# The last layer normalisation of a mixture-of-depths block split into unpicked and picked rows

## The diff under test

The layer normalisation at the end is done on two sets of rows. Unpicked rows: statistics of X at stage 6, before anything is added (variance times the square of `keep`, which is 2 for them), and X is scaled in place at stages 9 and 10, with a scale of 0 for picked rows (`member`); GpSimd scales 8 of a part's 16 batches in two passes, ScalarE 8. Picked rows: `mix` and `final_rows` make the sum in the gathered layout, its statistics and its scale are taken there, and the scatter carries finished rows. After the additions X is stored at once, in 16 transfers. There are 14 stages, and every engine takes the oldest part first in a step. The products of `wt` with G are joined by products of `keep` with G. The diff, cut to its core:

```diff
-    STAGES = 15
+    STAGES = 14
...
-    return [(p, t - p) for p in reversed(range(PARTS)) if 0 <= t - p < STAGES]
+    return [(p, t - p) for p in range(PARTS) if 0 <= t - p < STAGES]
...
-        a, m = OB * p, OB * p + (OB // 2 if p >= 2 else 0)
-        if m > a:
-            sp.wait_ge(by_dve, OB // 2 * (p - 1))
-            sp.dma_start(dst[:, a:m, :], st.X[:, a:m, :]).then_inc(gone, 16)
-        sp.wait_ge(by_act, sum(OB // 2 if q >= 2 else OB for q in range(p + 1)))
-        sp.dma_start(dst[:, m:a + OB, :], st.X[:, m:a + OB, :]).then_inc(gone, 16)
-    sp.wait_ge(gone, 16 * (PARTS + 2))
+        for half, ready in ((0, ra_sb), (1, rb_sb)):
+            sp.wait_ge(ready, 2 * (p + 1))
+            for g in range(PG):
+                b = OB * p + NB * g + NB // 2 * half
+                sp.dma_start(dst[:, b:b + NB // 2, :], st.X[:, b:b + NB // 2, :]).then_inc(gone, 16)
+    sp.wait_ge(gone, 16 * PARTS * 2 * PG)
...
-    def lower(p):
+    def normal(p):
         done(pool, ga_ps, p)
-        pool.wait_ge(k_sb, 1)
-        b = slice(OB * p, OB * p + OB)
-        nc.gpsimd.tensor_tensor(st.X[:, b, :], st.X[:, b, :],
-                                keep[:, b].unsqueeze(2).to_broadcast([S, OB, D]), ALU.mult).then_inc(xk_sb, 1)
+        pool.wait_ge(zr_sb, 3 * p + 3)
+        b = slice(OB * p, OB * p + NB)
+        nc.gpsimd.tensor_tensor(st.X[:, b, :], st.X[:, b, :], st.RSTD[:, b].unsqueeze(2).to_broadcast([S, NB, D]),
+                                ALU.mult).then_inc(by_pool, 1)
+        pool.wait_ge(by_pool, 2 * p + 1)
+        nc.gpsimd.tensor_tensor(st.X[:, b, :], st.X[:, b, :], st.SHIFT[:, b].unsqueeze(2).to_broadcast([S, NB, D]),
+                                ALU.add).then_inc(by_pool, 1)
...
-    def weigh(p):
-        done(pool, x2_sb, p)
-        done(pool, sel_sb, p)
-        nc.gpsimd.tensor_tensor(xw[:, p], x2[:, p].unsqueeze(2).to_broadcast([R, PG, 2, D]),
-                                wP[:, p].unsqueeze(3).to_broadcast([R, PG, 2, D]), ALU.mult).then_inc(xw_sb, 1)
...
+    def flags():
+        seq(vec.tensor_reduce(member[:], G[:].rearrange("p g (b k) -> p (g b) k", k=K16), AX.X, ALU.add))
+        seq(vec.tensor_tensor(twice[:], keep[:], keep[:], ALU.mult))
+        seq(vec.tensor_reduce(pair[:], w["own"][:].rearrange("p (r e) -> p e r", e=2), AX.X, ALU.add))
+        settle()
+        seq(vec.tensor_scalar(member[:], member[:], -1.0, 1.0, ALU.mult, ALU.add))
+        settle()
+        vec.tensor_tensor(member[:], member[:], keep[:], ALU.mult).then_inc(flag_sb, 1)
+
...
+    def mix(p):
+        done(dve, xk_sb, p)
+        for g in range(PG):
+            last = vec.scalar_tensor_tensor(out=x1[:, p, g], in0=x1[:, p, g], scalar=wk[:, p, g:g + 1], in1=xsel[:, p, g],
+                                            op0=ALU.mult, op1=ALU.add)
+        last.then_inc(z_sb, 1)
+
     def final_rows(p):
         done(dve, h2_ps, p)
-        done(dve, x1_sb, p)
-        vec.tensor_tensor(x2[:, p], ps[:, p, 0, 0:PG * D].rearrange("p (g d) -> p g d", g=PG), x1[:, p], ALU.add).then_inc(x2_sb, 1)
+        done(dve, z_sb, p)
+        for g in range(PG):
+            vec.scalar_tensor_tensor(out=y[:, p, g], in0=ps[:, p, 0, D * g:D * g + D], scalar=wk[:, p, g:g + 1], in1=x1[:, p, g],
+                                     op0=ALU.mult, op1=ALU.add).then_inc(y_sb, 1)
+        for g in range(PG):
+            dve.wait_ge(y_sb, PG * p + g + 1)
+            vec.bn_stats(ys[:, p, g, :], y[:, p, g]).then_inc(ys_sb, 1)
+        done(dve, ys_sb, p, PG)
+        row_variance(dve, vec, yc_sb, lambda k: 8 * p + k, yv_sb, ys[:, p], ym[:, p], yd[:, p], yv[:, p], yw[:, p])
+
+    def final_scale(p):
+        done(dve, yr_sb, p)
+        vec.reciprocal(yd[:, p], yr[:, p]).then_inc(yp_sb, 1)
+        dve.wait_ge(yp_sb, 2 * p + 1)
+        vec.tensor_tensor(yp[:, p], yd[:, p].unsqueeze(2).to_broadcast([R, PG, 2]),
+                          pair[:].unsqueeze(1).to_broadcast([R, PG, 2]), ALU.mult).then_inc(yp_sb, 1)
+        dve.wait_ge(yp_sb, 2 * p + 2)
+        for g in range(PG):
+            for e in range(2):
+                last = vec.tensor_scalar(xw[:, p, g, e], y[:, p, g], ym[:, p, g:g + 1], yp[:, p, g, e:e + 1], ALU.subtract, ALU.mult)
+        last.then_inc(xw_sb, 1)
...
         done(dve, ready, p, 2)
-        done(dve, xk_sb, p)
+        done(dve, by_pool, p, 2)
+        done(dve, by_act, p, NB)
...
-    def statistics(p, half, ready):
-        done(dve, ready, p, 2)
-        for g in range(PG):
-            for k in range(4):
-                b = OB * p + NB * g + 4 * half + k
-                vec.bn_stats(st.STATS[:, b, :], st.X[:, b, :]).then_inc(st_sb, 1)
+    def statistics(p):
+        for b in range(OB * p, OB * p + OB):
+            vec.bn_stats(st.STATS[:, b, :], st.X[:, b, :]).then_inc(st_sb, 1)
 
     def constants(p):
-        dve.wait_ge(st_sb, stats_by[p])
+        done(dve, st_sb, p, OB)
         own = slice(OB * p, OB * p + OB)
-        row_variance(dve, vec, zc_sb, lambda k: 8 * p + k, zv_sb, st.STATS[:, own, :], st.MEAN[:, own],
-                     zd[:, p], zv[:, p], zw[:, p])
+        me, cve, mo, cvo = (st.STATS[:, own, k] for k in (1, 2, 4, 5))
+        seq(vec.tensor_tensor(st.MEAN[:, own], me, mo, ALU.add))
+        seq(vec.tensor_tensor(zd[:, p], me, mo, ALU.subtract))
+        seq(vec.tensor_tensor(zv[:, p], cve, cvo, ALU.add))
+        settle()
+        seq(vec.tensor_tensor(zw[:, p], zd[:, p], zd[:, p], ALU.mult))
+        seq(vec.tensor_scalar(st.MEAN[:, own], st.MEAN[:, own], 0.5, None, ALU.mult))
+        settle()
+        seq(vec.scalar_tensor_tensor(out=zd[:, p], in0=zw[:, p], scalar=D / 4, in1=zv[:, p], op0=ALU.mult, op1=ALU.add))
+        dve.wait_ge(flag_sb, 1)
+        settle()
+        vec.scalar_tensor_tensor(out=zv[:, p], in0=zd[:, p], scalar=1.0 / D, in1=twice[:, own], op0=ALU.mult,
+                                 op1=ALU.mult).then_inc(zv_sb, 1)
 
     def shift(p):
         own = slice(OB * p, OB * p + OB)
-        dve.wait_ge(zs_sb, p + 1)
+        done(dve, zs_sb, p)
         vec.reciprocal(st.RSTD[:, own], zs[:, p]).then_inc(zr_sb, 1)
-        dve.wait_ge(zr_sb, 2 * p + 1)
+        dve.wait_ge(zr_sb, 3 * p + 1)
+        vec.tensor_tensor(st.RSTD[:, own], st.RSTD[:, own], member[:, own], ALU.mult).then_inc(zr_sb, 1)
+        dve.wait_ge(zr_sb, 3 * p + 2)
         vec.scalar_tensor_tensor(out=st.SHIFT[:, own], in0=st.MEAN[:, own], scalar=-1.0, in1=st.RSTD[:, own],
                                  op0=ALU.mult, op1=ALU.mult).then_inc(zr_sb, 1)
 
-    def normal(p):
-        dve.wait_ge(zr_sb, 2 * p + 2)
-        for b in range(OB * p, OB * p + OB // 2):
-            vec.tensor_scalar(st.X[:, b, :], st.X[:, b, :], st.MEAN[:, b:b + 1], st.RSTD[:, b:b + 1],
-                              ALU.subtract, ALU.mult).then_inc(by_dve, 1)
-
...
                 scale_rows(p, x1, std2_sb, rs2_sb, hn2_sb)
+                shift(p)
+            if at == 10:
+                mix(p)
             if at == 11:
                 final_rows(p)
+                final_scale(p)
             if at == 12:
                 add_rows(p, 0, sa_ps, ra_sb)
             if at == 13:
                 add_rows(p, 1, sb_ps, rb_sb)
-            if at == 14:
-                shift(p)
         for p, at in at_stage(t):
             if at == 4:
                 done(dve, v3_ps, p)
                 own_values(p, 3, 0).then_inc(v3_sb, 1)
-            if at == 12:
-                statistics(p, 0, ra_sb)
-                counted += OB // 2
-            if at == 13:
-                statistics(p, 1, rb_sb)
-                counted += OB // 2
-                stats_by[p] = counted
+            if at == 0 and p == 0:
+                flags()
+            if at == 6:
+                statistics(p)
+            if at == 7:
                 constants(p)
-            if at == 14 and p >= 2:
-                normal(p)
...
-    def final_root(p):
-        done(act, zv_sb, p, 4)
-        nc.scalar.activation(zs[:, p], zv[:, p], ACT.Sqrt).then_inc(zs_sb, 1)
-
-    def normal(p):
-        act.wait_ge(zr_sb, 2 * p + 2)
-        for b in range(OB * p + (OB // 2 if p >= 2 else 0), OB * p + OB):
+    def stream_root(p):
+        done(act, zv_sb, p)
+        nc.scalar.activation(zs[:, p], zv[:, p], ACT.Sqrt, bias=tiny[:]).then_inc(zs_sb, 1)
+
+    def normal(p, part):
+        done(act, zr_sb, p, 3)
+        for b in range(OB * p + NB + 4 * part, OB * p + NB + 4 * part + 4):
             nc.scalar.activation(st.X[:, b, :], st.X[:, b, :], ACT.Identity, scale=st.RSTD[:, b:b + 1],
                                  bias=st.SHIFT[:, b:b + 1]).then_inc(by_act, 1)
+
+    def kept_rows(p):
+        done(act, x1_sb, p)
+        for g in range(PG):
+            last = copy(xsel[:, p, g], xsel[:, p, g], scale=wk[:, p, PG + g:PG + g + 1])
+        last.then_inc(xk_sb, 1)
+
+    def final_root(p):
+        done(act, yv_sb, p, 4)
+        nc.scalar.activation(yr[:, p], yv[:, p], ACT.Sqrt).then_inc(yr_sb, 1)
...
```

(57 more changed lines are left out.)

## The program it belongs to

```python
weights = (x @ router_w)[..., 0] + router_b[0]      # b = 64, s = 128
topv, topi = jax.lax.top_k(weights, k)              # k = 16, over the tokens
sel_mask = (weights > topv[:, -1][:, None])         # the kc = 15 picked tokens
sel_idx = jnp.sort(topi[:, :kc], axis=1)
x_sel = x[bidx, sel_idx]                            # then attention among the picked
x1 = x_sel + o
x2 = x1 + jax.nn.gelu(rmsnorm(x1, ln2) @ w1) @ w2
proc = x2 * w_sel[..., None]
out = jnp.zeros_like(x).at[bidx, sel_idx].set(proc)
return out + x * (1.0 - sel_mask)[..., None]
...
x = _layernorm(x + _L1_ffn_ref(x, ...), axis=-1)
```

## The kernel as it stood

| what | value |
|---|---|
| median of 3 runs | 2078.97 us (2077.91 to 2088.59) |
| profiled execution | 2086.16 us, its span 2084.2 us |
| phase_f | from 1931.7 us to the end |
| seven variance operations of one part, VectorE | 1.1 us (2066.32 to 2067.37) |
| scatter of one half, TensorE | 1.1 us at 2036.2, 2.1 us at 2050.4 |
| gelu of one part, ScalarE | 1.1 us for two banks |
| stores of the output | 4 MB in six transfers, issued from 2062.6 us on |
| busy in the stretch 2042 to 2063 | PE 7.4, VectorE 20.3, ScalarE 6.6, GpSimd 1.7 us |
| busy in the stretch 2063 to 2085 | PE 0, VectorE 8.8, ScalarE 12.6, GpSimd 0 us |

### Profiler output for the unedited kernel

The page is one execution under the profiler, slowest core; times in us unless marked ns, Lnnn a source line. Parts: engine busy times, 40 slices in busy tenths (PEclk is TensorE's granted clock), DMA queues, the critical chain, the costliest instruction groups (busy, mean ns, idle before and its releaser), DMA issues. The chain is left out here.

```text
span 2084.2 us, 53238 instructions
## 1 busy us (share of the span) xinstructions
PE 1919.0 (92%) x17968; PEld 1363.1 (65%) x17968; DVE 1378.2 (66%) x3138; ACT 1126.2 (54%) x2453; POOL 809.5 (39%) x808
## 2 busy tenths in 40 slices
PE   7999879999979999999997999998999999998793
PEld 6999746666644444444444775447888888887572
DVE  4777769999834544545545993435777777777646
ACT  4777578888833333333334653334656566655434
POOL 1221168888813333333333440003444444443040
PEclk9999879999989999999998998999999999999676
DMA  4521211111115212112110004763322323221102
GB/s 177 155 40 30 46 46 55 53 54 53 50 42 170 82 42 81 55 67 81 41 81 1 0 2 196 307 278 88 86 83 81 88 75 88 78 86 51 32 3 81
DMA packets 132578, 166.92 MB, mean 80 GB/s; under 512 B 7449, under 2 KB 121369, under 8 KB 122777
## 3 DMA queue, kind: packets, MB, share of 16 engines
q1 hardware_dynamic: 131780, 165.46, 24.3%
q10 hardware_dynamic: 720, 0.46, 0.1%
HBM read 116.85 MB, written 48.78 MB: 79 GB/s over the span
## 5 line engine op out<-in xcount | busy, mean ns | idle before, releaser
L882 POOL TENSOR_TENSOR c_gu<-c_tb,c_sg 128x512 f32<-128x512 f32 x128 | 161.8, 1264 | 332.1 <-PE c_ps_y L927 164.9
L1518 POOL TENSOR_TENSOR e_pn<-e_p,e_rc 128x1232 f32<-128x1232 f32 x64 | 219.4, 3427 | 179.1 <-DVE e_rc L1751 179.1
L1016 ACT ACTIVATE c_sg<-c_ps_a 128x512 f32<-128x512 f32 x160 | 95.5, 597 | 239.3 <-PE c_ps_b L912 239.1
L1603 PE MATMUL e_ps<-e_vo,EW 128*128 128x128 f32 x1280 | 173.8, 275 | 2.9 <-ACT EW L1671 2.9
L1572 PE MATMUL e_ps<-cT,e_g 128*128 (+1 forms) x1024 | 166.8, 296 | 5.2 <-ACT EW L1658 5.2
L1671 ACT ACTIVATE EW<-e_ps 128x512 f32<-128x512 f32 (+1 forms) x192 | 99.9, 522 | 124.4 <-PE e_ps L1592 124.4
L911 PE MATMUL c_ps_a<-c_h,w_c_w 128*128 128x512 f32 x320 | 167.0, 604 | 0.0
L912 PE MATMUL c_ps_b<-c_h,w_c_w 128*128 128x512 f32 x320 | 164.3, 595 | 0.0
L927 PE MATMUL c_ps_y<-c_gu,w_c_w 128*128 128x512 f32 x320 | 163.3, 592 | 0.5 <-POOL c_gu L882 0.5
L1603 PEld LDWEIGHTS e_ps<-e_vo,EW 128*128 128x128 f32 x1280 | 158.9, 192 | 3.8 <-issue 3.8
L1559 PE MATMUL e_ps<-EW,e_xT 128*128 128x308 f32 x512 | 149.5, 433 | 12.4 <-ACT EW L1658 12.4
(11 more groups left out here) (381 smaller groups left out, 4472.7 us busy)
## 6 DMA issues: line engine op xcount, KB each, us to landing
e_vo<-vo_dram SPq DMA_DIRECT2D x64, 640.0 KB, 4.5
vo_dram<-e_vb SPq DMA_DIRECT2D x38, 1024.0 KB, 3.8
c_cb<-cb_dram SPq DMA_DIRECT2D x32, 1024.0 KB, 5.5
b_vb<-ctxb_dram SPq DMA_DIRECT2D x64, 208.0 KB, 2.4
XT<-xT_dram SPq DMA_DIRECT2D x1, 3584.0 KB, 13.5
a_xa<-x_dram SPq DMA_DIRECT2D x1, 3584.0 KB, 21.7
sums_dram<-a_xa SPq DMA_DIRECT2D x14, 256.0 KB, 3.6
X<-sums_dram SPq DMA_DIRECT2D x7, 512.0 KB
```

The lines of the kernel that those rows point to most:

```text
L882: nc.gpsimd.tensor_tensor(gu[:, i % GR, :], tb[:, i % 2, :], sg[:, q, :], ALU.mult).then_inc(gp_sb, 1)
L1518: nc.gpsimd.tensor_tensor(pn[:, s % 2, 0:SC, :], p[:, s % 2].rearrange("p h k -> p k h"), rc[:, s % 2].unsqueeze(1).to_broadcast([S, SC, H ...
L1603: last = nc.tensor.matmul(ps_y[:, 0:D], pT[:, s % 2, j, :], vo[:, s, j, :], start=j == 0, stop=j == PC - 1)
```

## Expected

The prediction took the end to be bound by what follows part 3's down projection, 40 us with VectorE the long leg. 23 - 2 - 2 - 9 = 10 to 11 us gained gave 2067 us, range 2055 to 2079.

## Measured

Change in run time: +0.68%.

The changed kernel takes 2099.78 us (median of 5 runs, 2098.41 to 2104.97) against 2088.59 us of the kernel before in the same job: a ratio of 1.0068, 95% interval 1.0047 to 1.0089. The medians lie 11.2 us apart; by the ratio, which uses all runs, the change costs about 14 us, where 12 us were to be gained. (The five times of the kernel before lie in two groups, 2077.9 and 2079.0 and then 2088.6 to 2089.7, so its median alone is a poor measure here.) The profiled execution has a span of 2098.6 us; the last phase begins at 1932.49 us (1931.69 before) and lasts 166.1 us where it lasted 152.5 (span 2084.2), so 13.6 of the 14.4 us between the two profiled executions lie in it.

A forecast was written before the change was run, and what follows sets the result against it.

The forecast's parts named there:

- The mechanism at the end: After part 3's down projection: statistics of all rows and row scaling leave the 40 us tail, 23 us less.
- strongest rival: Attention and late steps: VectorE blocks hold up steps, six grow over 4 us each, about 2090 us; slower 0.09.
- The tail behind the last down projection: End of kernel, after part 3's down projection: about 17 us left, 23 less than now.
- the finished rows: In the tail: updates, statistics and variance steps about 2.5 us, root 0.3, scale and four weighings 1.4.
- the scatters and additions: In the tail, after the scale and weighings: two scatters and two additions, about 4.8 us.
- from the last addition to the end: End of the tail: the store, 8.4 us now, perhaps 7 with half the bytes.
- Statistics fit, with 1 to 2 us of delay: Until 2042 us: VectorE busy only 8.2 of 22 us, so statistics fit there with 1 to 2 us of delay.
- ScalarE's waits for gelu and root: Steps 11 to 14: final root before next gelu, table changes, 8-row scaling; 3 us for each of three steps, 9 in all.
- TensorE's added products: Early on: four more small products a part, 3.9 us of TensorE, perhaps 2 on the path.

## Afterwards

### Why the prediction was wrong

The forecast was 2067 us, 12 below the 2079 known then; the change cost 14 instead (2099.78 us, ratio 1.0068), an outcome that the forecast gave a chance of 0.09. The mechanism at the end was right. The step that failed is the price of the work moved into the steps before: the forecast set 1 to 2 us of delay for the statistics and nothing for GpSimd's passes, and with both left out the last phase was 19.9 us shorter.

**The main cause.** The work that left the tail went into steps in which VectorE works in strict order and holds up all others. The tail behind the last down projection shrank from 40.1 to 16.5 us, 23.6 gained; the last down projection moved from 112.4 to 149.6 us after the start of the phase, 37.2 lost; and the phase began 0.8 us later. Together that is 14.4 us. Of the 37.2, two things on VectorE account for 19.9 us in the traces: the statistics of 64 batches, and small operations that stood still while GpSimd read SBUF, the on-chip memory. With GpSimd's two passes and 15 of 16 statistics left out, the kernel took 2081.0 us, a ratio of 0.9988 (0.9977 to 1.0000) where the change had 1.0068. So without these two the slowdown is gone. The forecast had half of this as its strongest rival: VectorE's blocks of 3 us hold up the steps, and if each of six late steps grows by over 4 us, the gain is lost. From the start of part 0's output to the end of part 3's down projection the changed kernel took 65.6 us instead of 31.2, 5.7 us more for each of six steps.

**The tail behind the last down projection: right in sum, with luck in the terms.** Forecast 17 us, measured 16.5: 3.8 us to the finished rows (4.2 had been set), 7.0 for the scatters and additions (4.8 had been set), 5.7 from the last addition to the end (7 to 8.4 had been set). The last two errors about cancel. Each of the two scatters took 2.1 us, at a granted clock of 0.50 after 2085 us.

**"Statistics fit, with 1 to 2 us of delay": wrong, they cost 10.7 us.** With 15 of 16 statistics of each part left out the phase shrank from 166.1 to 155.4 us. VectorE was busy for 8.2 us of 22, and the forecast read the rest as free time. But its idle time lay between operations that waited for TensorE or ScalarE, and each block of 3.1 us stood ahead of the addition that opens the next step, on which the squares, the root, the norm and TensorE's next product hang. A busy share tells how much time an engine has, not whether it has it between the right two operations.

**The lock-out by GpSimd: not foreseen, 10.0 us.** The forecast has no term for GpSimd's two passes, which take 3.8 us a part and replace a doubling of 3.65. With the two passes left out, the phase shrank by 10.0 us and the median to 2090.1 us. In the changed kernel VectorE operations with two SBUF inputs on 16 columns took up to 1.87 us instead of 0.17, and ended 0.03 us behind GpSimd's. The trace of the kernel before had the sign of it. There the first of two equal operations of the rotation met GpSimd's spreading of the keys (timeline before):

```profile
1971.64 1.89 POOL L1952 TENSOR_TENSOR mod_kM<-mod_sq,mod_wf_head 128x1024 f32<-128x1024 f32 x1 [2.16 <-ACT mod_sq L2231]
1971.92 1.89 DVE L2097 TENSOR_TENSOR mod_qk<-mod_sc,mod_sm 128x256 f32<-128x256 f32 x1
1973.73 0.41 DVE L2098 TENSOR_TENSOR mod_qk<-mod_sc,mod_sm 128x256 f32<-128x256 f32 x1
```

1.89 us against 0.41 for the same shape. The Trainium skill, SBUF — State Buffer, section Who interferes with whom, says that a VectorE instruction with two SBUF inputs contends with a GpSimd instruction that reads SBUF, that the port pair which they share is an exclusive lock, and that a VectorE instruction with at most one SBUF input outside the two-port modes does not contend. By that rule the trace agrees on both sides: operations with two SBUF inputs stood until GpSimd's end, and statistics (one input) did not:

```profile
2003.38 3.18 DVE L2182 BATCH_NORM_STATS2 STATS<-X 128x6 f32<-128x128 f32 x16
2003.41 1.90 POOL L1962 TENSOR_TENSOR mod_kM<-mod_sq,mod_wf_head 128x1024 f32<-128x1024 f32 x1
```

3.18 us for 16 rows, as long as with GpSimd idle (3.18 in the kernel before).

**The order of the parts: not priced.** The change also turned the order in a step from youngest part first to oldest first, and the forecast had no term for it. With the order alone put back, the changed kernel took 2092.1 us, a ratio of 1.0025 instead of 1.0068, about 9 us. The outputs of the four parts, 7 to 16 us apart in the changed kernel, were 5 us apart again. With the oldest first, VectorE did the second norm of an old part, which waits twice for ScalarE, and only then the softmax of the youngest. With the statistics and the passes left out the order was worth 3 us only, so it and they are largely the same loss seen from two sides; their shares cannot be added. Part of the link shows in the trace with the order put back: the passes then held up other VectorE operations, for 7.5 us in all and not 11.1.

**ScalarE's waits for gelu and root: right in kind, its size not settled.** The forecast set 3 us for each of three late steps, 9 in all, from table loads, final roots and the scaling of 8 rows. With the statistics and the passes left out and the youngest part first, the four down projections ended 8.3 us apart on the average, 3.9 before: 4.4 us a step, 13.3 for three, on a chain of ScalarE alone with laps of 7.9 us. With the oldest part first and the same omissions, the stretch from part 3's output to its down projection was 9.2 us longer than before. No run took ScalarE's work away there. In the changed kernel, with all roots replaced by the identity and eleven table loads gone with them, the phase was 5.4 us shorter.

**TensorE's added products: 2 us set, not measured apart.** The products of `keep` kept TensorE busy for 3.8 us, as forecast. Part 0's output began 84.0 us after the start of the phase instead of 81.2, and 81.9 with the statistics and the passes left out.

**TensorE's clock: not foreseen.** Part 0's down projection took 3.78 us, 1.95 before. The windows (length, busy us of PE, PEld, DVE, ACT, POOL, granted clock, DMA) of the changed kernel over the four down projections, then those of the kernel before, one ahead of them and one over the first:

```profile
2043.90:2047.70 3.80, 3.80 (x19) 3.80 (x18) 3.80 (x19) 0.12 (x1) 0.00 (x0) 0.50 0.01 2
2061.10:2064.90 3.80, 3.80 (x19) 3.75 (x18) 2.33 (x7) 3.79 (x11) 1.29 (x1) 0.50 0.00 0
2071.20:2073.20 2.00, 2.00 (x19) 1.99 (x18) 1.81 (x4) 2.00 (x7) 0.00 (x0) 1.00 0.21 57
2079.10:2082.10 3.00, 3.00 (x20) 2.74 (x18) 1.84 (x4) 2.59 (x5) 0.00 (x0) 0.66 0.36 100
```

```profile
2012.00:2020.00 8.00, 8.00 (x98) 7.26 (x96) 2.54 (x7) 3.25 (x6) 7.38 (x3) 0.50 0.01 2
2030.60:2032.60 2.00, 2.00 (x19) 2.00 (x18) 0.61 (x3) 1.97 (x4) 0.00 (x0) 1.00 0.00 0
```

The granted clock was 0.50 (the level of 1.2 GHz) in two of them and 1.00 (2.4 GHz) in the third. Ahead of the two TensorE had idled for 6.0 us (to 2038.9) and 7.8 us (to 2059.1). Before, it had 1.00 in all four and was busy without a gap; but it had also been busy without a gap from 2012 to 2026 us, at 0.50. So these rows do not show what set the level. At 2.0 us each the four would take 4.6 us less; that is part of the sums above, and no run changed the clock alone. Over the whole phase the mean granted clock was 0.69 before and 0.70 in the changed kernel. What is left of the 37.2 us beside the two items on VectorE (17.3) is order, ScalarE and clock, and these runs do not part them cleanly.

### What to carry to other kernels

Before work is moved into a part of a kernel where an engine looks idle, look for the two operations between which it will stand, and for who waits for the second; here a block of 3 us on VectorE was passed on to all engines, once a step. Where GpSimd works on SBUF, look in the trace for small VectorE operations that end with it: here each tiny operation with two SBUF inputs that met a GpSimd pass waited for the end of that pass, up to 1.87 us for 0.17 us of work. A shorter tail is worth only what the steps ahead do not give back, and a tail is paid once where a step is paid for each part.

### What the runs showed of the hardware

- A VectorE operation on 128x16 elements with two SBUF inputs (tensor_tensor or scalar_tensor_tensor) took 1.75 to 1.87 us beside a GpSimd pass of 1.9 us, 0.17 us otherwise, and ended 0.03 us behind it.
- A table load stood in ScalarE's timeline with 1.28 us and the next function began 0.01 us behind it (load at 2036.59, root at 2037.88); the square ahead of the load had ended 0.02 us before it began. The Trainium skill, ScalarE: Activation LUTs, section What ACT_TABLE_LOAD costs, gives 1283 ns for the load and about 2.66 us with a drain for a switch. The load agrees; a whole switch here took 1.3 us, and the measurement decides.
